# Near rows by one fp32 matmul a slot in place of three bf16 ones, and twelve gathers a tile in place of thirteen

## What was changed

The one-hot matrices and `vacant` are fp32, the rows stay whole in two buffers of `heads`, and a slot is one fp32 matmul. The splitting of the rows by ScalarE and VectorE is gone, at the start as well as later. The table has 26.7 slots a tile on average in place of 23.1, all tiles have seven rounds in place of six (the first of a graph had five), and FAR is 12 in place of 13, MORE 13 in place of 12. The one-hot matrices of a tile are made by 8 instructions on average in place of 7. The bias is split inside the first steps, and TensorE waits for weights and bias at its first layer. The diff, cut to its core:

```diff
 PLAN = (
-    (12, 4, 3),
-    (12, 3, 3, 2, 1, 1, 1, 1),
-    (9, 4, 2, 2, 2, 1, 1, 1, 1, 1),
-    (8, 4, 2, 2, 1, 1, 1, 1, 1, 1, 1, 1),
...
+    (18, 4, 3),
+    (13, 5, 3, 2, 1, 1, 1, 1, 1),
+    (10, 4, 3, 2, 2, 2, 1, 1, 1, 1),
+    (9, 4, 3, 2, 2, 2, 2, 1, 1, 1, 1),
...
-FAR = 13
+FAR = 12
...
-        vacant = sb("vacant", [HOTS, 4, P], BF16)
+        vacant = sb("vacant", [HOTS, 4, P], F32)
...
-        hot = sb("hot", [P, 2, HOTS * P], BF16)
+        hot = sb("hot", [P, 2, HOTS * P], F32)
...
-        heads = sb("heads", [P, CH, C], F32)
-        parts = sb("parts", [P, 2 * CH * PARTS, C], BF16)
+        heads = sb("heads", [P, 2, CH, C], F32)
...
                 a = Tile(pair, u, 0)
-                if a.t == PG - 2 and a.there and not (a.fixed and a.g + 2 >= B):
-                    sp.wait_ge(lo_ready, chunks_done(a.g + 1, CH - 1))
+                if a.t == PG - 1 and a.there and not (a.fixed and a.g + 2 >= B):
+                    sp.wait_ge(near_ready, rounds_done(a.g, a.t, ROUNDS[a.t] - 1))
                     sp.sem_inc(heads_begun, 1)
-                    sp.dma_start(heads[:], x_near[a.g + 2]).then_inc(heads_in, 16)
+                    sp.dma_start(heads[:, a.side, :, :], x_near[a.g + 2]).then_inc(heads_in[a.side], 16)
+                if a.fixed and a.T == -3:
+                    sp.wait_ge(bias_split, 5)
+                    for n in range(PARTS):
+                        sp.dma_start(b_stack[n:n + 1, :], b_parts[:, n, :]).then_inc(bias_in, 16)
+                if a.fixed and a.T == -2:
+                    sp.dma_start(heads[:, 1, :, :], x_near[1]).then_inc(heads_in[1], 16)
 
             for i in range(2):
                 sp.sem_inc(stored[i], 16)
-            for T in range(2):
-                load_adj(Tile(0, T, 0))
-            sp.dma_start(heads[:], x_near[0]).then_inc(heads_in, 16)
+            load_adj(Tile(0, 0, 0))
+            sp.dma_start(b_row[:], bias.rearrange("(a o) -> a o", a=1)).then_inc(bias_row_in, 16)
+            load_adj(Tile(0, 1, 0))
+            sp.dma_start(heads[:, 0, :, :], x_near[0]).then_inc(heads_in[0], 16)
             for T in range(2):
                 load_x(Tile(0, T, 0))
-            sp.dma_start(b_row[:], bias.rearrange("(a o) -> a o", a=1)).then_inc(weights_in, 16)
             sp.dma_start(w_sb[:], w.rearrange("(k p) o -> p k o", p=P)).then_inc(weights_in, 16)
-            sp.wait_ge(bias_split, 5)
-            for n in range(PARTS):
-                sp.dma_start(b_stack[n:n + 1, :], b_parts[:, n, :]).then_inc(bias_in, 16)
-            sp.wait_ge(lo_ready, chunks_done(0, CH - 1))
-            sp.dma_start(heads[:], x_near[1]).then_inc(heads_in, 16)
...
-            def part(side, c, n, k=1):
-                at = (side * PARTS + n) * CH + c
-                return parts[:, at:at + k, :]
-
-            def make_hi(g, side, c, k=1):
-                act.wait_ge(heads_in, 16 * g + 16)
-                if c == 0 and k == 1:
-                    act.wait_ge(near_ready, rounds_done(g - 1, 0, -1))
-                act.activation(part(side, c, 0, k), heads[:, c:c + k, :], ACT.Copy).then_inc(hi_ready, k)
-
-            def make_mid(g, side, c, k=1):
-                act.wait_ge(rest_of_hi, chunks_done(g, c + k - 1))
-                act.activation(part(side, c, 1, k), heads[:, c:c + k, :], ACT.Copy).then_inc(mid_ready, k)
-
-            def make_lo(g, side, c, k=1):
...
-                if a0.there and not (a0.fixed and a0.g + 1 >= B):
-                    g, side, t = a0.g + 1, 1 - a0.side, a0.t
-                    if t < CH:
-                        make_hi(g, side, t)
-                    if 1 <= t < CH + 1:
-                        make_mid(g, side, t - 1)
-                    if 2 <= t < CH + 2:
-                        make_lo(g, side, t - 2)
+                if a0.fixed and a0.T == -LEAD:
+                    act.wait_ge(bias_row_in, 16)
+                    act.activation(b_parts[:, 0, :], b_row[:], ACT.Copy).then_inc(bias_split, 1)
...
-            make_hi(0, 0, 0, CH)
-            make_mid(0, 0, 0, CH)
-            make_lo(0, 0, 0, CH)
...
                 if k == 0:
                     pe.wait_ge(hot_ready, done(a.T))
                     pe.wait_ge(vacant_in[a.i], 16 * a.before + 16)
-                    pe.wait_ge(lo_ready, chunks_done(a.g, CH - 1))
+                    pe.wait_ge(heads_in[a.side], 16 * a.pass_ + 16)
                 if k == BUFFERS:
                     pe.wait_ge(near_copied, done(a.T))
                 else:
                     pe.wait_ge(near_taken, taken(a.g, a.t, k - BUFFERS if k > BUFFERS else k + 1 - BUFFERS))
                 for s in range(k * ROUND, min((k + 1) * ROUND, NEAR[a.t])):
                     c = CELLS[a.t][s][0]
-                    for n in range(PARTS):
-                        mm = pe.matmul(near_ps[:, buffer_of(a, k), s - k * ROUND:s - k * ROUND + 1, :],
-                                       hot[:, a.i, s * P:(s + 1) * P],
-                                       parts[:, (a.side * PARTS + n) * CH + c, None, :],
-                                       start=(n == 0), stop=(n == PARTS - 1), skip_group_check=True)
+                    mm = pe.matmul(near_ps[:, buffer_of(a, k), s - k * ROUND:s - k * ROUND + 1, :],
+                                   hot[:, a.i, s * P:(s + 1) * P], heads[:, a.side, c, None, :], start=True,
+                                   stop=True, skip_group_check=True)
                 mm.then_inc(near_ready, 1)
...
                     near(a1, 5)
+                    near(a1, 6)
...
-            def find(a, inner, middle):
-                def between():
...
                     find_more(a)
+                    dve.wait_ge(near_taken, taken(a.g, a.t, ROUNDS[a.t] - 1))
...
-            def take_hi(g, side, c, k=1):
-                at = side * PARTS * CH + c
-                dve.wait_ge(hi_ready, chunks_done(g, c + k - 1))
-                dve.tensor_tensor(heads[:, c:c + k, :], heads[:, c:c + k, :], parts[:, at:at + k, :],
-                                  ALU.subtract).then_inc(rest_of_hi, k)
...
                 if a1.there:
                     take_near(a1, 5)
+                    take_near(a1, 6)
```

More of the change, by code:

```diff
@@ L78, in build @@
     assert FAR < KEPT == 2 * WORD and x_near.shape[2] == CH and HOTS <= P // 4
-    assert CH + 2 < PG - 1 and 2 + BUFFERS <= min(ROUNDS) and NR <= 6 and min(NEAR) >= ROUND and FIRST < CH <= FIRST + BANK // P
+    assert CH + 2 < PG - 1 and 2 + BUFFERS <= min(ROUNDS) and NR <= 7 and min(NEAR) >= ROUND and FIRST < CH <= FIRST + BANK // P
     x_rows = x.rearrange("b n c -> (b n) c")
@@ L185, in build @@
         weights_in = sem("weights_in")
+        bias_row_in = sem("bias_row_in")
         bias_split = sem("bias_split")
@@ L194, in build @@
         heads_begun = sem("heads_begun")
-        heads_in = sem("heads_in")
+        heads_in = [sem(f"heads_in{i}") for i in range(2)]
         sign_ready = sem("sign_ready")
@@ L243, in build @@
         stored = [sem(f"stored{i}") for i in range(2)]
[L244 to L248, removed]
         vec = sem("vec")
@@ L268, in buffer_of @@
             return (a.side * ROUND_SUM + ROUND_AT[a.t] + k) % BUFFERS
-        def chunks_done(g, c):
-            return g * CH + (c + 1 + BASE)
         class Tile:
@@ L280, in __init__ @@
                 self.side = turn % 2
+                self.pass_ = pair + turn // 2
                 self.i = self.t % 2
@@ L564, in finish @@
                                scale=rstd[:, at]).then_inc(result_ready, 1)
-            def part(side, c, n, k=1):
-                at = (side * PARTS + n) * CH + c
-                return parts[:, at:at + k, :]
-            def make_hi(g, side, c, k=1):
-                act.wait_ge(heads_in, 16 * g + 16)
-                if c == 0 and k == 1:
-                    act.wait_ge(near_ready, rounds_done(g - 1, 0, -1))
-                act.activation(part(side, c, 0, k), heads[:, c:c + k, :], ACT.Copy).then_inc(hi_ready, k)
-            def make_mid(g, side, c, k=1):
-                act.wait_ge(rest_of_hi, chunks_done(g, c + k - 1))
-                act.activation(part(side, c, 1, k), heads[:, c:c + k, :], ACT.Copy).then_inc(mid_ready, k)
-            def make_lo(g, side, c, k=1):
-                act.wait_ge(rest_of_mid, chunks_done(g, c + k - 1))
-                act.activation(part(side, c, 2, k), heads[:, c:c + k, :], ACT.Copy).then_inc(lo_ready, k)
             def step(pair, u):
@@ L622, in step @@
                     make_mask(next)
-                if a0.there and not (a0.fixed and a0.g + 1 >= B):
-                    g, side, t = a0.g + 1, 1 - a0.side, a0.t
-                    if t < CH:
-                        make_hi(g, side, t)
-                    if 1 <= t < CH + 1:
-                        make_mid(g, side, t - 1)
-                    if 2 <= t < CH + 2:
-                        make_lo(g, side, t - 2)
+                if a0.fixed and a0.T == -LEAD:
+                    act.wait_ge(bias_row_in, 16)
```

(40 more changed lines are left out.)

## What the kernel has to compute

```python
mask = A != 0                                   # A: 8 graphs of 2048 x 2048
scores = jnp.where(mask, -jnp.arange(N), neg_inf)
vals, idx = jax.lax.top_k(scores, S)            # S = 25: the first 25 neighbours by number
valid = vals > neg_inf
feats = jax.vmap(lambda x, i: x[i])(X, idx)     # X: 8 x 2048 x 256, fp32
feats = jnp.where(valid[..., None], feats, neg_inf)
agg = feats.max(axis=2)
degree = mask.sum(axis=-1)
agg = jnp.where((degree <= S)[..., None], jnp.maximum(agg, 0.0), agg)
h = jnp.concatenate([X, agg], axis=-1)
out = jax.nn.relu(jnp.einsum('bnf,fo->bno', h, W) + b)
return _layernorm(X + out, axis=-1)
```

## Baseline

| | kernel before |
|---|---|
| time, median of 3 runs | 2898.82 us (2897.8 to 2905.85) |
| profiled execution: time / span | 2898.66 / 2896.9 us |
| TensorE (PE) busy | 2051.9 us, 71% |
| VectorE (DVE) busy | 2180.6 us, 75% |
| ScalarE (ACT) busy | 1638.0 us, 57% |
| GpSimd (POOL) busy | 1838.4 us, 63% |
| mean granted clock of TensorE | 0.844 |
| moved by DMA | 426.83 MB, 147 GB/s |

### Profiler output for the unedited kernel

One profiled execution on the slowest core, in us unless ns is written; L12 is line 12 of the kernel. 1 busy time (PEld: TensorE's weight loads), 2 busy tenths in 40 slices (PEclk: granted clock), 3 DMA queues, 4 the chain that ended last, 5 costly groups with the idle time before them and its releaser, 6 DMA issues.

```text
span 2896.9 us, 51549 instructions
## 1 busy us (share of the span) xinstructions
PE 2051.9 (71%) x15664; PEld 1499.4 (52%) x15664; DVE 2180.6 (75%) x4849; ACT 1638.0 (57%) x3441; POOL 1838.4 (63%) x1861
## 2 busy tenths in 40 slices
PE   2787487737765677778767877747776777778774
PEld 1565355525544555555555555535554555556553
DVE  2877687858766887788777877758877878777885
ACT  5765356636554565566656665536655666565631
POOL 1666566666656666666656666666666666666774
PEclk9998788879887898887888888878898887888897
DMA  3565675566756566656665566675666556655564
GB/s 147 160 150 143 115 175 147 159 111 155 171 144 140 121 158 157 166 145 157 144 175 146 148 155 144 172 129 140 157 145 173 152 144 160 142 163 142 152 107 82
DMA packets 143769, 426.83 MB, mean 147 GB/s; under 512 B 37953, under 2 KB 54850, under 8 KB 126018
## 3 DMA queue, kind: packets, MB, share of 16 engines
q0 software_dynamic: 82176, 224.50, 41.0%
q1 hardware_dynamic: 61250, 198.45, 19.1%
HBM read 405.28 MB, written 16.78 MB: 146 GB/s over the span
## 4 chain that ended last, share of the span: by engine, by line
DMA 50%; issue 23%; POOL 12%; DVE 6%; PE 4%; ACT 2%; POOLq 1%; DVEq 0%; SPq 0%; ACTq 0%
DMA got<-in_x,index 50%; POOL got L429 11%; DVE got L945 3%; PE out_ps L736 2%; PE near_ps L718 1%; POOL got_more L429 1%; DVE got L834 1%; ACT sign L513 1%; POOLq L436 1%; PE out_ps L673 0%; DMA w_sb<-in_L_gnn_W 0%; ACT val L508 0%; POOLq L454 0%; PE out_ps L726 0%; PE out_ps L732 0%
## 5 line engine op out<-in xcount | busy, mean ns | idle before, releaser
L429 POOL DMA_INDIRECT got<-in_x,index x1664 | 1782.3, 1071 | 1017.7 <-issue 525.0
L718 PE MATMUL near_ps<-parts,hot 128*128 128x256 bf16 x8880 | 1114.6, 282 | 166.4 <-DVE got L834 160.0
L718 PEld LDWEIGHTS near_ps<-parts,hot 128*128 128x128 bf16 x8880 | 886.1, 102 | 419.7 <-DVE got L834 208.7
L834 DVE TENSOR_TENSOR got<-near_ps,got 128x1024 f32<-128x1024 f32 (+2 forms) x632 | 749.6, 1186 | 212.7 <-PE near_ps L718 203.8
L945 DVE TENSOR_TENSOR got<-got 128x2048 f32<-128x2048 f32 (+3 forms) x512 | 593.2, 1159 | 286.2 <-DMA got<-in_x,index 271.8
L726 PE MATMUL out_ps<-ident_f,agg 128*128 128x128 f32 x256 | 70.5, 369 | 456.9 <-DVE agg L950 456.0
L539 ACT ACTIVATE got<-near_ps 128x1024 f32<-128x1024 f32 x128 | 130.9, 1023 | 435.4 <-PE near_ps L718 435.4
L726 PEld LDWEIGHTS out_ps<-ident_f,agg 128*128 128x128 f32 x256 | 31.9, 175 | 466.4 <-issue 466.4
L544 ACT ACTIVATE agg_t<-out_ps 128x256 f32<-128x256 f32 x128 | 49.2, 384 | 384.0 <-PE out_ps L726 383.7
L527 ACT ACTIVATE far<-val,beyond 128x128 bf16<-128x128 f16 (+7 forms) x488 | 253.6, 589 | 0.1
L736 PE MATMUL out_ps<-w_sb,xx_sb 128*128 128x256 f32 x512 | 247.1, 633 | 0.0
(11 more groups left out here) (124 smaller groups left out, 2029.7 us busy)
## 6 DMA issues: line engine op xcount, KB each, us to landing
adj_sb<-in_adj_turned SPq DMA_DIRECT2D x128, 1024.0 KB, 5.3
xx_sb<-in_x_both SPq DMA_DIRECT2D x128, 256.0 KB, 6.0
got<-in_x,index POOLq DMA_INDIRECT x1664
out<-result SPq DMA_DIRECT2D x128, 128.0 KB, 4.6
heads<-in_x_near SPq DMA_DIRECT2D x8, 1536.0 KB, 10.2
hot<-vacant SPq DMA_DIRECT2D x80, 6.0 KB
got_more<-in_x,index_more POOLq DMA_INDIRECT x48, 7.1
w_sb<-in_L_gnn_W SPq DMA_DIRECT2D x1, 512.0 KB
```

The costliest lines, as they stand in the source:

```text
L429: pool.indirect_dma_start(out=to, out_offset=None, in_=x_rows, in_offset=bass.IndirectOffsetOnAxis(ap=at, axis=0)).then_inc(landed, 16)
L718: mm = pe.matmul(near_ps[:, buffer_of(a, k), s - k * ROUND:s - k * ROUND + 1, :], hot[:, a.i, s * P:(s + 1) * P], parts[:, (a.side * PARTS ...
L834: dve.tensor_tensor(got[:, a.i, FAR:FAR + n, :], near_ps[:, buffer_of(a, k), 0:n, :], got[:, a.i, FAR:FAR + n, :], ALU.max).then_inc(near_ ...
```

## Timing with the edit

The edit cost 3.8% of the run time.

The changed kernel took 3015.88 us, median of 10 runs (3006.4 to 3017.04), against 2902.66 us of the kernel before in 10 runs beside it: a ratio of 1.0377, 95% interval 1.0359 to 1.0396. It is slower by 113 us, where 2835 us had been predicted. The profiled execution took 3018.28 us, its span is 3016.5 us.

A forecast was written before the change was run, and what follows sets the result against it. The prediction took the chain of gathers as the bound: about -215 us of gathers, some 165 us given back by TensorE and VectorE becoming limits, and -15 us at the start, giving about 2835 us, range 2740 to 2980.

The forecast's parts named there:

- The gathers set the pace before, and one fewer frees at most 215 us: Chain of waits along the gathers: 1.68 us each, so taking 128 away frees at most 215 us if nothing replaces them.
- A fp32 matmul costs 0.44 us a slot against 0.376: TensorE's near rounds: 3416 slots at 0.44 us make 1503 us instead of 1115, about +390 us, or 3.0 us a tile.
- VectorE gets about 200 us more: VectorE: added slots +130 us, fp32 one-hot writes about +200, splitting and a reduction row gone -120; net about +200 us.
- TensorE has 457 us of waiting for the aggregate and 166 us between rounds to put the new work into, so TensorE and VectorE give back some 165 us: TensorE's idle time takes the near work; becoming limits themselves, TensorE and VectorE give back some 165 us of the gathers' gain.
- The strongest way to the other side, 0.8 us a tile and 3000 us: TensorE's fixed stage order leaves the 457 us unusable; every tile lengthens by 0.8 us, about 3000 us; slower overall had 0.33.
- The start, -15 us: Kernel start: a ladder of five passes over the heads, like the 2.76 us one, goes away, about 15 us less.

## Afterwards

### Why the prediction was wrong

The prediction was 2835 us (2740 to 2980), with 0.57 for faster; the kernel took 3015.88 us against 2902.66 us.

**Main cause.** Between two aggregates TensorE and VectorE work in one closed loop: VectorE's maxima over near rounds free the PSUM buffers, TensorE fills them in a fixed order of stages, and the reduction waits for VectorE's last maximum. What the change adds where one of the two works and the other waits for it adds to every tile. The loop's own work came to about 18.9 us a tile before (20.95 us a tile, less the 2.07 us by which the stage from the first maximum to the reduction was longer than the 1.25 us it takes without gathers) and is 21.84 us after. Taken stage by stage, the change took 2.05 us of waiting for gathers and 0.47 us of reduction off a tile, and put 1.68 us on VectorE's stage and 1.73 us on TensorE's rounds 0 and 1: a net loss of 0.89 us, of 20.95.

The 3.41 us have two parts. With twelve gathers and the larger table, but bf16 as before, they were 1.93 us, so that the kernel still gained: 2872.82 us against 2939.11 us. Of them 0.78 us are in TensorE's stage, for a reason that the code and the record counts show: with seven rounds both rounds 0 and 1 of the next tile stand behind VectorE's last two maxima (24 records of three bf16 matmuls a slot), where with six rounds only round 1 did (12 records in 103 of 104 tiles). The other 1.48 us came with fp32. Fp32 is cheap where VectorE waits for gathers anyway and dear where it doesn't: on the old table with 13 gathers it cost 16 us, with the splitting and its start gone as in the change (2954.76 against 2939.11 us), on the new one 146 us (3018.71 against 2872.82 us). Two runs show the two fp32 parts of it separately: with the one-hot matrices written in bf16 and the fp32 matmuls kept, the kernel took 2902.35 us, and with three bf16 matmuls a slot and the fp32 one-hot matrices kept 2905.5 us, against 3018.71 us of the changed kernel. Taking either one back is worth about 115 us, and alone undoes the whole loss against the 2940 us of the kernel before. The two don't add up: with both back and the splitting with them the kernel was faster by 146 us. (The 3018.71 us and the 2905.5 us are from one chip, 2902.35 and 2872.82 us from another, on which the changed kernel wasn't run; it moved by only 3 us between its two comparisons. In the run with bf16 one-hot matrices TensorE multiplied by zeros, so that an effect of the data on its clock isn't ruled out.)

Point by point:

- *The gathers set the pace before, and one fewer frees at most 215 us.* Right in kind: VectorE's wait for gathers before the reduction was 271.8 us, and it is 9.3 us now. How much one gather fewer frees (1.68 us by the forecast's working) no run shows, since the longer loop covered the gathers in every run with twelve of them. What decided was how much room the gathers left above the loop, 2.07 us a tile, and the reduction's 0.47 us for a row fewer.
- *A fp32 matmul costs 0.44 us a slot against 0.376.* Mis-sized a little, 0.48 us, and for a wrong reason. A fp32 matmul shows as two records; the 512 records of the layer were 256 matmuls of 0.88 us each, most of them at a lowered clock (the kernel before was granted 0.50 from 1518.6 to 1522.0 us, in the layer of one tile). At full clock (granted 1.00) eight slots took 3.62 us (0.45 each) against 2.78 us for eight slots of three bf16 matmuls (0.35 each), 1.30 times. By the Trainium skill, "FP8 and Floating Point Precision", TensorE Precision Notes, true fp32 takes four passes through the array. Four against three bf16 matmuls would be 1.33, an estimate from that page, and the 1.30 of the trace is near it.
- *VectorE gets about 200 us more.* Right in size: one-hot matrices +148 us, maxima +143 us, splitting and one row of the reduction away, 2180.6 to 2354.6 us busy. An instruction for 1536 columns took 952 ns with fp32 output and 567 ns with bf16, one for 256 columns 285 and 211 ns, so 0.52 and 0.28 ns a column. By the Trainium skill, "VectorE: DVE Perf Modes", The perf-mode tier table, tensor_scalar runs in a 4x mode on bf16 in SBUF and 2x on fp32. The table has no row for this case, an fp16 input in both kernels and only the output fp32 or bf16; the trace's 1.9 between the two is near its 2.
- *TensorE has 457 us of waiting for the aggregate and 166 us between rounds to put the new work into, so TensorE and VectorE give back some 165 us.* **This is the step that failed.** The waits of one engine were read as room for its new work. Of the 457 us, 148 us fell into the four tiles with an overflow, and during the waits between rounds VectorE was at work in the same loop; only the wait for gathers, 2.07 us an ordinary tile, was room for both engines together. Against it stood 3.41 us a tile of new time in the loop, about 420 us over 123 ordinary tiles, where 165 had been given back, a number for which no working is given. The forecast took the two engines as parallel limits, of which the larger counts; in the stretches where one waits for the other they are in series, and both count. Taking 113 us of one-hot writes off VectorE gave 116 us, of which about 80 us came in VectorE's own stage (0.65 us a tile) and the rest with TensorE's clock, below. Taking 322 us of near matmuls off TensorE gave 113 us, because only rounds 0 and 1 stand where VectorE waits for them (3.36 to 2.44 us a tile); the other stages didn't change.
- *The strongest way to the other side, 0.8 us a tile and 3000 us.* The size is what came: 0.95 us a tile more over the 123 ordinary tiles between the first and the last aggregate, 116 us; the four tiles with an overflow 15 us more; 11 us less up to the first aggregate. But that it came so near is luck. By the forecast's own terms it would have been 1.3 us a tile (3.0 us of near time less 1.68 us of a gather), and it had all of the loss on TensorE, where half of the new time in the loop, 1.68 of 3.41 us, is in VectorE's stage.
- *The start, -15 us.* Right in kind: the first tile's signs start at 9.47 us in place of 33.75, and the first aggregate is ready at 88.8 us in place of 100.2.

TensorE's clock added to it. After a wait of 1.80 us for VectorE, the 16 records of rounds 0 and 1 took 5.41 us at a mean granted clock of 0.68, where 16 records at full clock took 3.62 us; part of them ran at 1.2 GHz, the others at 2.4 GHz. They took over a quarter longer than the shortest in 27 of 110 tiles of the changed kernel, after a mean wait of 1.7 us against 0.9 us in the other tiles, and in 9 of 107 with the one-hot matrices in bf16, where the wait for VectorE before these rounds was shorter in all (157 in place of 220 us). Eighteen tiles at 1.8 us are an estimate of 32 us, or 0.26 us a tile, of the 116 us by which that run was faster. It isn't peculiar to fp32: with three bf16 matmuls a slot the same rounds were as slow in 24 of 112 tiles. What brings the clock down in one tile and not in the next was not isolated.

### What to carry to other kernels

Before new work is put into an engine's idle time, follow the loop from one result to the next over all engines and add what lies on it: the room is the time in which every engine of the loop waits for something outside it (here 2.07 us a tile for gathers), not the idle time that one engine shows. A dtype change has a price on the engine that writes the operand as well as on the one that multiplies by it. When one term is taken off a path, ask at once which loop is next and how far below it lies: here less than 2.1 us of 21.

### What was not expected of the hardware

- The kernel before took 2902.66 us in the first comparison and 2939.11 and 2940.07 us in the two later ones, on two chips; the changed kernel took 3015.88 us in the first and 3018.71 us in the last. The kernel that waits for gathers differs by 1.3% from one comparison to the next, the one that doesn't by 0.1%. Whether the chip makes the difference was not isolated.
- With one bf16 matmul a slot the mean granted clock of TensorE fell from 0.92 to 0.657: near matmuls that need about a quarter of the time at full clock (0.12 us a bf16 matmul, by the 2.78 us for 24, against 0.45 us) took 706.4 us in place of 1648.6, and the fp32 matmuls of the layer grew from 342.9 to 504.7 us.
